# Attends placed inside the bursts of exps, and smaller groups of work between the steps of a scan

## The chip, the cores and the metric

The kernel runs on the eight cores of one Trainium2 chip. Every core does the same program on its own inputs: two cores share one of the four sequences, each computes the first layer and the recurrence for all 512 tokens, and in the later layers it finishes every second token. The metric is the device time of the slowest core in microseconds (us). The profile, and every row shown here, is of one execution, on its slowest core (core 6).

## The reference, cut to what matters

Four attention layers follow each other, x having 4 x 512 tokens of 128 features and the context 4 x 154 tokens:

```python
# L0: cross attention, 8 heads of 16; then a recurrence over the 512 tokens
x = residual + mha(layernorm(x), layernorm(ctx))
U = (layernorm(x) @ W_in.T + b_in) @ Bmat
s = silu(s @ A.T) + U[t]                  # for t = 0 ... 511, one after the other
x = x + states @ Cmat + (probs.mean(1) @ W_prog.T + b_prog)
# L1: cross attention, 16 heads of 8, then layernorm
# L2: causal self attention (L2S below), cross attention (L2X), MLP with gelu
# L3: causal attention, 16 heads of 64, on the context; output
```

## The kernel before, in words

**The scan.** The recurrence is the backbone. Each of its 511 steps is a product of one column on TensorE (kind "scan", the line in the tensor block that writes SCAN) and a silu on ScalarE (line 1252). The next product reads what the silu wrote, so a step cannot start before the step ahead of it has ended. All matrix products are issued through the helper at line 867.

**Batches.** 512 tokens are four batches of 128. When 128 tokens of the scan are done, that batch goes through state_out, L1 and the preparation of L2S, and two batches make a tile for L2S and L2X. All of it is put between the scan's steps.

**Who sets the order.** `make_plan` writes one list of steps, and every engine walks it in order, each doing its part. In the loop over t each scan step gets one slot: an item from `main` (the work of the batch that became ready) or from `aside_work` (keys and values of L3, later the first tile's L2S and L2X), or nothing (`None`). Up to t = 384 `main` goes first; behind it an item of `aside_work` goes first, and an empty slot of one list is filled by the other. TensorE does a slot's item between two products of the scan, with a warm matmul (one that nobody reads) ahead of it; a slot without work on TensorE has a longer one. `PAUSE` is 16 empty slots, in which the DMAs of an operand's split land.

**One attention batch.** `slow_maxima` puts in slots the products for the row maxima ("max", reduced on VectorE, line 1461), their negation and split ("negmax"), and the turning of the maxima into extra rows of the queries ("negmaxT": four small products into bank G1 for each half of the heads, then a cast on VectorE, line 1416). The second half waits for the first half's cast (`g1_free`). While the scan runs, all maxima share one bank.

**Bursts.** Exp and silu need different tables of ScalarE. So the scores of a batch and their exps (line 1231) are done in one slot, a burst: four warm or value products, then score after score with a warm matmul or a projection between them. A score needs its bank, one of two, to have been read by the exp two units ahead of it (`wait(pe, p_ready, st.u - 1)`). There are five: L0 of batches 1 to 3 together, L1 of batch 0, L1 of batch 1, L2S, and L1 of batch 2 joined with L2X. The step behind a burst holds four 512-column warm matmuls.

**Products.** `products` puts the attends (probabilities times values, in float32) into slots behind the burst, one unit's tile ("full", four products in strips of 32 rows) or one part of the 26 left-over keys ("left") in each; then VectorE copies the sum out (line 1477). "weigh" turns it back, VectorE divides by the sums (lines 1494 and 1495), "attendedT" turns it once more, and "back" multiplies by W_o, and VectorE adds to the residual (line 1527). weigh and back use bank G0, attendedT bank G1; each waits until VectorE has emptied its bank.

```python
    def products(layer, b):
        return [x for unit in layer.units(b) for x in attend(layer, b, unit)] + [None] + attended(layer, b) + \
            [back(layer, b, 1), None]
```

In L0, back and state_input (layer norm, turn, "u1", "u2") were done once for the three batches.

## Time and profile before

| what | value |
|---|---|
| median of 3 runs | 517.07 us (515.43 to 517.7) |
| the profiled execution | 515.12 us |
| its span, from the first to the last instruction | 513.0 us |
| TensorE, busy share of the span | 89% |
| ScalarE, busy share | 31% |
| VectorE, busy share | 37% |
| chain that ended last, share of TensorE | 80% |

TensorE's busy share counts the warm matmuls, so it says little; the scan's steps and what lengthens them are read from ScalarE's timeline, where each silu shows how long ScalarE sat idle ahead of it and who ended that.

### The profile page before, as it was taken

What the parts mean: (1) busy time and instruction counts of PE and PEld (TensorE: products, weight loads), DVE (VectorE), ACT (ScalarE), POOL (GpSimd) and SP (SyncE); (2) the same over time, 40 slices, a digit from 0 to 9 for tenths busy, and PEclk for the clock granted to TensorE, in tenths of its full rate; (3) what the DMA queues carried; (4) which work ended last, traced back from release to release, by engine and by line L of the source; (5) the groups of instructions that cost most, each with busy time, mean ns of one, the idle gap of its engine ahead of it and who ended that gap; (6) DMA issues with size and microseconds to landing.
All of it is one profiled execution on the core that took longest, in us unless ns stands there. A gap on an engine that the chain in (4) does not pass through costs nothing.

```text
span 513.0 us, 9544 instructions; the slowest of 8 cores (510.2 to 513.0 us)
## 1 busy us (share of the span) xinstructions
PE 458.1 (89%) x3767; PEld 256.2 (50%) x3767; DVE 192.1 (37%) x575; ACT 158.9 (31%) x631; POOL 28.2 (6%) x60
## 2 busy tenths in 40 slices
PE   1388999999999999999999899999777888689987
PEld 0143455554445544445555444565445534348775
DVE  2544155332232521233332245215345772532612
ACT  1012325322343233352225433633240024037020
POOL 2108200000000000000000000000000000000000
PEclk9998999999999999999999999999887998989999
DMA  4493100300100200000200020000100100000000
GB/s 113 94 270 133 48 1 6 73 3 1 31 1 1 64 15 11 22 1 1 51 13 1 3 62 1 1 2 1 32 0 2 31 1 1 1 2 1 0 7 6
DMA packets 24388, 14.23 MB, mean 28 GB/s; under 512 B 20786, under 2 KB 23346, under 8 KB 24082
## 3 DMA queue, kind: packets, MB, share of 16 engines
q1 hardware_dynamic: 24056, 12.89, 9.6%
q10 hardware_dynamic: 288, 0.73, 0.5%
q8 instruction: 31, 0.51, 0.4%
q14 instruction: 13, 0.11, 0.1%
HBM read 10.19 MB, written 3.42 MB: 27 GB/s over the span
## 4 chain that ended last, share of the span: by engine, by line
PE 80%; DVE 10%; ACT 4%; issue 3%; DMA 2%; POOL 1%; DVEq 0%; SPq 0%; POOLq 0%; ACTq 0%
PE bank L867 78%; DVE negmax L1461 2%; DMA residual<-in_x 2%; ACT probs L1231 1%; ACT L1252 1%; PE bank L1102 1%; PE bank L899 1%; POOL rstd L851 1%; PE bank L1117 1%; DVE normed L1334 1%; DVE stats L1320 0%; DVE attended L1477 0%; ACT L1231 0%; DVE parts L1280 0%; DVE L_attendedT L1545 0%
## 5 line engine op out<-in xcount | busy, mean ns | idle before, releaser
L867 PE MATMUL bank<-warm_columns,warm_weights 128*128 128x128 bf16 (+2 forms) x999 | 244.7, 311 | 4.5 <-ACT probs L1231 2.2
L867 PEld LDWEIGHTS bank<-states_and_inputs,params 128*65 128x65 f32 x1022 | 100.5, 135 | 127.0 <-ACT states_and_inputs L1252 117.2
L1252 ACT ACTIVATE states_and_inputs<-bank 64x1 f32<-64x1 f32 x511 | 83.9, 164 | 198.8 <-PE bank L867 198.7
L867 PE MATMUL bank<-states_and_inputs,params 128*65 128x1 f32 x1022 | 140.6, 207 | 0.9 <-ACT states_and_inputs L1252 0.6
L867 PEld LDWEIGHTS bank<-warm_columns,warm_weights 128*128 128x128 bf16 x999 | 89.5, 113 | 15.8 <-issue 8.6
L1461 DVE TENSOR_REDUCE negmax<-bank 128x2 f32<-128x320 f32 (+4 forms) x100 | 53.5, 548 | 70.3 <-PE bank L867 70.1
L1231 ACT ACTIVATE probs<-bank 128x512 f32<-128x512 f32 x64 | 37.0, 596 | 28.2 <-PE bank L867 27.7
L851 POOL TENSOR_TENSOR rstd<-rstd 128x1 f32<-128x1 f32 (+2 forms) x19 | 11.3, 592 | 424.0 <-DVE rstd L1325 424.0
L867 PE MATMUL bank<-L_queries,L_keys 102*128 102x128 bf16 (+4 forms) x224 | 24.2, 253 | 2.5 <-DVE L_queries L1416 1.9
L867 PE MATMUL bank<-L_keys,L_queries 96*128 96x160 bf16 (+2 forms) x96 | 24.8, 332 | 1.8 <-DVE negmax L1461 1.0
L867 PEld LDWEIGHTS bank<-L_queries,L_keys 102*128 102x128 bf16 (+4 forms) x224 | 18.0, 128 | 10.3 <-issue 3.0
L1477 DVE COPY attended<-bank 128x512 f32<-128x512 f32 (+1 forms) x10 | 5.8, 585 | 44.1 <-PE bank L867 44.1
L867 PE MATMUL bank<-consts 128*128 128x512 bf16 (+3 forms) x56 | 18.5, 330 | 0.0
L1416 DVE CAST L_queries<-bank 3x512 bf16<-3x512 f32 (+1 forms) x14 | 9.8, 697 | 15.3 <-PE bank L867 15.2
L867 PEld LDWEIGHTS bank<-L_keys,L_queries 96*128 96x128 bf16 (+1 forms) x96 | 11.2, 134 | 7.6 <-DVE negmax L1461 4.9
L1494 DVE RECIPROCAL reciprocals<-bank 128x16 f32<-128x16 f32 (+2 forms) x20 | 4.3, 217 | 26.8 <-PE bank L867 15.1
L1527 DVE TENSOR_TENSOR residual<-bank,residual 128x128 f32<-128x128 f32 (+1 forms) x10 | 3.2, 318 | 29.1 <-PE bank L867 29.1
L867 PE MATMUL bank<-L2S_queries,L2S_keys 102*128 102x128 bf16 x96 | 9.7, 228 | 2.2 <-DVE L2S_queries L1416 1.6
L1477 DVE COPY L_attended<-bank 128x512 f32<-128x512 f32 x2 | 1.4, 692 | 27.1 <-PE bank L867 27.1
L867 PE MATMUL bank<-normedT_own,params 128*128 128x128 f32 x56 | 9.9, 323 | 1.0 <-DVE residual L1527 0.5
L867 PE MATMUL bank<-consts,negmax_parts 128*6 128x128 bf16 (+2 forms) x98 | 10.0, 232 | 0.8 <-issue 0.4
L867 PE MATMUL bank<-probs,L_values 128*16 128x128 f32 (+1 forms) x192 | 10.5, 309 | 0.0
(170 smaller groups left out, 419.6 us busy)
## 6 DMA issues: line engine op xcount, KB each, us to landing
params<-in_params SPq DMA_DIRECT2D x1, 2125.0 KB, 16.7
parts_dram<-parts SPq DMA_DIRECT2D x10, 192.0 KB, 2.2
params<-in_params SPq DMA_DIRECT2D x1, 1670.0 KB, 11.0
L2S_keys<-parts_dram SPq DMA_DIRECT2D x8, 96.0 KB
parts_dram<-parts SPq DMA_DIRECT2D x3, 240.0 KB, 2.7
consts<-in_consts SPq DMA_DIRECT2D x1, 672.0 KB, 17.5
parts_dram<-parts SPq DMA_DIRECT2D x1, 576.0 KB, 3.2
L_queries<-parts_dram SPq DMA_DIRECT2D x1, 576.0 KB
```

The source lines that it names most:

```text
L851: nc.gpsimd.tensor_tensor(RS[0:p, 1, at:at + n], RS[0:p, 0, at:at + n], RS[0:p, 2, at:at + n], ALU.pow).then_inc(rstd_ready, 1)
L867: return nc.tensor.matmul(out, lhsT, rhs, start=start, stop=stop, skip_group_check=True)
L899: ins = nc.tensor.transpose(G0[:, b * C:(b + 1) * C], rows, ident())
L1102: ins = nc.tensor.transpose(G0[:, p * 128:(p + 1) * 128], OS[side][:, p * C:(p + 1) * C], ident())
L1117: nc.tensor.transpose(G1[:, 0:C], CTK[:, side, :], ident()).then_inc(g1_full, 1)
L1231: nc.scalar.activation(out, SBK[st.u % 2][:, 0:w], ACT.Exp).then_inc(p_ready, 1)
L1252: nc.scalar.activation(ZU[0:S, t:t + 1], SCAN[0:S, t:t + 1], ACT.Silu).then_inc(silu_ready, 1)
L1334: ins = nc.vector.tensor_scalar(out[0:p, first + b, :], src[0:p, first + b, :], MV[0:p, at + b, 0:1], RS[0:p, 1, at + b:at + b + 1], ALU.s ...
L1416: nc.vector.tensor_copy(*negmax_rows(st)).then_inc(g0_free if st.args[-1] else g1_free, 1)
L1461: nc.vector.tensor_reduce(NMX[:, slot, h0:h0 + n_h], MB[i][:, 0:n_h * n].rearrange("p (h n) -> p h n", h=n_h), AXX, ALU.max, negate=True). ...
L1477: nc.vector.tensor_copy(OS[side][:, 0:n], OB[i][:, 0:n]).then_inc(o_free, 1)
L1494: link(nc.vector.reciprocal(REC[:, 0:n], w[:, :, layer.hd]))
```

## The change

- In a burst, an attend stands behind a score of a later unit, where a warm matmul stood, the left parts in pairs; the last ones stand behind the last score. `products` has no attends any more. L0's burst has its own order, `first_burst`, with the first batch's weigh in it; batch 2 of L0 uses the aside bank and copy.
- The value products of L3 move: part 1 from behind the first L1 burst to the head of the second, part 2 from there to the head of L2S's.
- A turned maximum is two steps of two groups each, in two slots; VectorE's cast comes behind the second. A masked maximum (L2S) is two steps, product and mask, in two slots.
- L0's back and state_input are done batch by batch. Empty slots are added or taken away at some places, and the keys of L3 start at slot 204 instead of 198.

```diff
@@ -178,7 +178,7 @@
 
     def aside(layer, b):
 
-        return layer in (L2S, L2X) and b == 0
+        return layer in (L2S, L2X) and b == 0 or layer is L0 and b == 2
 
     def max_bank():
 
...
@@ -302,25 +302,33 @@
                 first, second = next((n for i, n in operands if i is None), (0, 0))
                 loaded = sorted({x for x in operands if x[0] is not None})
                 stacked = (loaded, first, 0) if m == 0 else ([], 0, second if m == len(layer.max_banks(b)) // 2 else 0)
+            masks = slow and layer.own_keys
             add("max", layer, b, m, stacked, *max_bank(), o_last[2],
-                needs["batch", layer.name, b] % SLOTS, mx=1, ba=int(m == 0))
-
-        def turned(half):
-
-            g0 = int(half and not scanning[0])
+                needs["batch", layer.name, b] % SLOTS, not masks, mx=int(not masks), ba=int(m == 0))
+            if masks:
+                needs["masked", b, m] = plan[-1].args[4]
+
+        def mask(m):
+            add("mask_max", layer, b, m, needs["masked", b, m], needs["batch", layer.name, b] % SLOTS, mx=1)
+
+        def turned(half, groups):
+
+            g0, last = int(half and not scanning[0]), int(groups[-1] == 3)
             add("negmaxT", layer, b, half, needs["batch", layer.name, b] % SLOTS, needs["nm", layer.name, b],
-                "dve" if g0 else by, g0, g0=g0, g1=1 - g0)
+                "dve" if g0 else by, g0, groups, g0=g0 * last, g1=(1 - g0) * last)
             needs["negmax", layer.name, b] = (count["g0"] if g0 else 0, count["g1"])
 
-        return [lambda m=m: one(m) for m in range(len(layer.max_banks(b)))] + [lambda: negate(layer, b), None, None] + \
-            [lambda half=half: turned(half) for half in range(1 if layer.wide else 2)]
+        n = len(layer.max_banks(b))
+        if slow:
+            pause = [nothing] if (layer, b) in ((L1, NB - 2), (L2X, 0)) else [None]
+            return [x for m in range(n) for x in [lambda m=m: one(m)] + ([lambda m=m: mask(m), None] if layer.own_keys else pause)] + \
+                [lambda: negate(layer, b), None, None, None, lambda: turned(0, (0, 1)), lambda: turned(0, (2, 3)), None,
+                 lambda: turned(1, (0, 1)), lambda: turned(1, (2, 3)), None, None]
+        return [lambda m=m: one(m) for m in range(n)] + [lambda: negate(layer, b), None, None] + \
+            [lambda half=half: turned(half, (0, 1, 2, 3)) for half in range(1 if layer.wide else 2)]
 
     def slow_maxima(layer, b):
-
-        n, items = len(layer.max_banks(b)), maxima(layer, b)
-        pause = [None] * 2 if layer.own_keys else [nothing] if (layer, b) in ((L1, NB - 2), (L2X, 0)) else [None]
-        return [x for item in items[:n] for x in [item] + pause] + items[n:n + 1] + [None] + items[n + 1:-1] + [None] + \
-            items[-1:] + [None, None]
+        return maxima(layer, b, slow=True)
 
     def score(layer, b, unit):
         def step():
...
@@ -439,21 +447,32 @@
     PAUSE = [None] * 16
     context_work = [lambda t=t: keys3(t) for t in range(E3 // 128)] + [later("left3")]
 
-    def burst(*batches, before=(), between=(), after=()):
-
-        scores, beside = [score(layer, b, unit) for layer, b in batches for unit in layer.units(b)], list(between)
-        items = [x for item in scores for x in [item, beside.pop(0) if beside else warm_between]]
-        return ("burst", list(before) + [warm] * (len(BURST_WARM) - len(before)) + items[:-1] + list(after))
+    def burst(*batches, before=(), beside=None, after=()):
+
+        units = [(layer, b, unit) for layer, b in batches for unit in layer.units(b)]
+        held, items, beside = [], [], beside or {}
+        for k, batch_unit in enumerate(units):
+            items.append(score(*batch_unit))
+            if k == len(units) - 1:
+                break
+            if held and held[0][0] < k:
+                items += held.pop(0)[1]
+            elif k not in beside:
+                items.append(warm_between)
+            items += beside.get(k, [])
+            parts = attend(*batch_unit)
+            held += [(k, parts[i:i + 2]) for i in range(0, len(parts), 2)]
+        return ("burst", list(before) + [warm] * (len(BURST_WARM) - len(before)) + items +
+                [x for _, parts in held for x in parts] + attend(*units[-1]) + list(after))
 
     JOIN = "join"
 
     def products(layer, b):
-        return [x for unit in layer.units(b) for x in attend(layer, b, unit)] + [None] + attended(layer, b) + \
-            [back(layer, b, 1), None]
+        return [None] + attended(layer, b) + [None, back(layer, b, 1), None]
 
     def into_self(b, by="dve"):
 
-        own = [None, None] + own_queries(b // PER_BATCH, by) if b % PER_BATCH == PER_BATCH - 1 else []
+        own = [None] * 4 + own_queries(b // PER_BATCH, by) if b % PER_BATCH == PER_BATCH - 1 else []
         return norm("x", b, 1) + [later("affine", b, xd=1)] + own_keys(b) + own
 
     def second(b, by="dve"):
...
@@ -462,24 +481,30 @@
 
     keys_1, (values_1, values_1_left), operand_3, keys_2x, (values_2x, values_2x_left) = \
         key_prep(L1, "dve")[0], value_prep(L1), later("operand", L3), key_prep(L2X, "dve")[0], value_prep(L2X)
-    first = PAUSE + [None] * 8 + [x for b in range(1, NB) for x in slow_maxima(L0, b)] + \
-        [burst(*[(L0, b) for b in range(1, NB)], before=[values_1],
-               between=[warm_between, values_1_left, warm_between, keys_1, warm_between, values_2x, keys_2x],
-               after=[values_2x_left, operand_3])] + \
-        [x for b in range(1, NB) for x in products(L0, b)[:-2]] + [back(L0, 1, rest), None] + state_input(1, rest)
-
-    wide_values = [dict(before=[lambda: values3(0)], after=[lambda: values3(1)]), dict(before=[lambda: values3(2)])]
+    def first_burst():
+
+        def of(b):
+            return [attend(L0, b, unit) for unit in L0.units(b)]
+        scores = [score(L0, b, unit) for b in range(1, NB) for unit in L0.units(b)]
+        gaps = [[values_1_left], of(1)[0], of(1)[1] + [keys_1], of(1)[2], of(2)[0] + [values_2x], of(2)[1], [keys_2x], of(2)[2]]
+        return ("burst", [values_1] + [warm] * 3 + [x for item, gap in zip(scores, gaps + [[]]) for x in [item] + gap] +
+                [attended(L0, 1)[1]] + [x for parts in of(3) for x in parts] + [values_2x_left, operand_3])
+
+    first = PAUSE + [None] * 6 + [x for b in range(1, NB) for x in slow_maxima(L0, b)] + [first_burst()] + \
+        [None] + attended(L0, 1)[2:] + [attended(L0, 2)[1], None] + attended(L0, 2)[3:] + [attended(L0, 3)[1], back(L0, 1, 1)] + \
+        attended(L0, 3)[3:] + [None, back(L0, 2, 1), back(L0, 3, 1)] + [x for b in range(1, NB) for x in state_input(b, 1)]
+    wide_values = [dict(before=[lambda: values3(0)]), dict(before=[lambda: values3(1)])]
 
     chunk = [first] + [second(b) + PAUSE + slow_maxima(L1, b) + [burst((L1, b), **wide_values[b]) if b < NB - 2 else JOIN] +
                        products(L1, b) + into_self(b) for b in range(NB - 1)]
 
-    tile = PAUSE + slow_maxima(L2S, 0) + [burst((L2S, 0))] + products(L2S, 0) + front(L2X, 0, 1, "dve") + \
+    tile = PAUSE + [None] * 3 + slow_maxima(L2S, 0) + [burst((L2S, 0), before=[lambda: values3(2)])] + products(L2S, 0) + front(L2X, 0, 1, "dve") + \
         [later("prebias", "L2Xbo", "o", 0, 1, xd=1)] + PAUSE + slow_maxima(L2X, 0) + [JOIN] + products(L2X, 0)
     JOINED = burst((L1, NB - 2), (L2X, 0))
     scanning[0] = True
     main, after_burst = [], False
 
-    aside_work = [(198 + 5 * i, item) for i, item in enumerate(context_work)]
+    aside_work = [(204 + 5 * i, item) for i, item in enumerate(context_work)]
     for t in range(1, T):
         if t % C == 0 or t == 1:
             main = main + chunk[t // C]
...
@@ -1005,14 +1030,21 @@
                     for h in range(0, n_h, together):
                         ins = mm(out[:, h:h + together, :], q_op(layer, h0 + h, b, STACK),
                                  all_keys(layer, h0 + h, together, n))
-                    if layer.masked(b):
+                    if layer.masked(b) and whole:
                         w = min(n, SPAN)
                         ins = mm(out[:, :, n - w:n], K("identb"), K("mask")[:, 0:w].unsqueeze(1).broadcast_to([128, n_h, w]),
                                  start=False)
-                    ins.then_inc(mx_full, 1)
+                    if whole:
+                        ins.then_inc(mx_full, 1)
+                elif k == "mask_max":
+                    layer, b, m, i, _ = st.args
+                    n, n_h = layer.max_keys(b), layer.max_banks(b)[m][1]
+                    w = min(n, SPAN)
+                    out = MB[i][:, 0:n_h * n].rearrange("p (h n) -> p h n", h=n_h)[:, :, n - w:n]
+                    mm(out, K("identb"), K("mask")[:, 0:w].unsqueeze(1).broadcast_to([128, n_h, w]), start=False).then_inc(mx_full, 1)
                 elif k == "negmaxT":
 
-                    layer, b, half, slot, negated, _, g0 = st.args
+                    layer, b, half, slot, negated, _, g0, groups = st.args
                     bank, full = (G0, g0_full) if g0 else (G1, g1_full)
                     pe.wait_ge(consts_in[0], 16)
                     pe.wait_ge(nm_ready, negated)
...
@@ -1024,10 +1056,11 @@
                         ins = mm(G1[:, 0:C], NM3[:, slot, :], K("identb"))
                     else:
                         n = 3 * layer.per_tile
-                        for j in range(4):
+                        for j in groups:
                             g = 4 * half + j
                             ins = mm(bank[STACK:STACK + n, j * C:(j + 1) * C], NM3[:, slot, n * g:n * (g + 1)], K("identb"))
-                    ins.then_inc(full, 1)
+                    if groups[-1] == 3:
+                        ins.then_inc(full, 1)
                 elif k == "score":
 
                     layer, b, unit, turned, new, slot, _, _ = st.args
...
@@ -1453,8 +1486,9 @@
                             r, o = slice(32 * j, 32 * j + KL), (HS3 + 1) * j
                             ins = nc.vector.tensor_copy(VL[L3][r, :, o:o + HS3], G0[r, 0:256].rearrange("p (k n) -> p k n", k=4))
                     ins.then_inc(g0_free, 1)
-                elif k == "max":
-                    layer, b, m, _, i, _, _, slot = st.args
+                elif k == "mask_max" or k == "max" and st.args[-1]:
+                    layer, b, m = st.args[:3]
+                    i, slot = (st.args[4], st.args[7]) if k == "max" else st.args[3:]
                     h0, n_h = layer.max_banks(b)[m]
                     n = layer.max_keys(b)
                     dve.wait_ge(mx_full, st.mx + 1)
```

The rest of the diff carries the new argument `groups` and the new kind `mask_max` through the blocks of TensorE, ScalarE and VectorE.

## Rows read from the trace of the kernel before

**Rows 1.** The page: its first line, and the granted clock in 40 equal slices.
```profile
span 513.0 us, 9544 instructions; the slowest of 8 cores (510.2 to 513.0 us)
...
PEclk9998999999999999999999999999887998989999
```
**Rows 2.** Line 1252, the silu: duration in ns (min/median/max), first and last start.
```profile
L1252 ACT ACTIVATE states_and_inputs<-bank x511: 164/164/167, 45.5 to 361.9; 64x1 f32<-64x1 f32 x171
```
**Rows 3.** Timeline of ScalarE, five silus: start us, us, instruction, idle before it.
```profile
59.98 0.16 ACT L1252 ACTIVATE states_and_inputs<-bank 64x1 f32<-64x1 f32 x1 [0.37 <-PE bank L867]
...
286.43 0.16 ACT L1252 ACTIVATE states_and_inputs<-bank 64x1 f32<-64x1 f32 x1 [0.52 <-PE bank L867]
...
64.36 0.16 ACT L1252 ACTIVATE states_and_inputs<-bank 64x1 f32<-64x1 f32 x1 [0.49 <-PE bank L867]
...
65.62 0.17 ACT L1252 ACTIVATE states_and_inputs<-bank 64x1 f32<-64x1 f32 x1 [0.57 <-PE bank L867]
...
259.07 0.16 ACT L1252 ACTIVATE states_and_inputs<-bank 64x1 f32<-64x1 f32 x1 [0.47 <-PE bank L867]
```
**Rows 4.** The same view: silus behind back, u1, a keys3, the back of L2S.
```profile
108.73 0.16 ACT L1252 ACTIVATE states_and_inputs<-bank 64x1 f32<-64x1 f32 x1 [0.70 <-PE bank L867]
...
115.71 0.16 ACT L1252 ACTIVATE states_and_inputs<-bank 64x1 f32<-64x1 f32 x1 [0.98 <-PE bank L867]
...
173.97 0.16 ACT L1252 ACTIVATE states_and_inputs<-bank 64x1 f32<-64x1 f32 x1 [0.93 <-PE bank L867]
...
295.24 0.17 ACT L1252 ACTIVATE states_and_inputs<-bank 64x1 f32<-64x1 f32 x1 [1.01 <-PE bank L867]
```
**Rows 5.** Busy by stretch (us, PE PEld DVE ACT POOL, clock, DMA, GB/s): three bursts.
```profile
83.26:90.96 7.70, 7.31 (x87) 4.58 (x86) 5.06 (x23) 7.03 (x13) 0.00 (x0) 1.00 0.14 34
...
277.09:285.22 8.13, 7.39 (x65) 3.81 (x63) 0.00 (x0) 7.40 (x11) 0.00 (x0) 1.00 0.01 3
327.21:335.54 8.33, 7.53 (x69) 4.02 (x67) 0.00 (x0) 8.27 (x13) 0.00 (x0) 1.00 0.00 1
```
**Rows 6.** Timeline of TensorE, second L1 burst: a score, a warm, the next score.
```profile
226.59 0.39 PE L867 MATMUL bank<-L_queries,L_keys 102*128 102x128 bf16 x4
226.81 0.38 PE L867 MATMUL bank<-warm_columns,warm_weights 128*128 128x512 bf16 x1
227.12 0.40 PE L867 MATMUL bank<-L_queries,L_keys 102*128 102x128 bf16 x4
```
**Rows 7.** Timeline of ScalarE, the same burst: its exps and the load of Silu's table.
```profile
226.47 0.60 ACT L1231 ACTIVATE probs_left<-bank 128x512 f32<-128x512 f32 x1 [0.21 <-PE bank L867]
227.01 2.23 ACT L1231 ACTIVATE probs<-bank 128x512 f32<-128x512 f32 x4
229.26 1.28 ACT L1252 ACT_TABLE_LOAD   x1
```
**Rows 8.** Timeline of TensorE, attends behind the scan: left part, score, attend, score.
```profile
454.02 1.11 PE L867 MATMUL bank<-probs_left,L2X_values_left 128*128 128x128 f32 x8
454.97 0.39 PE L867 MATMUL bank<-L2X_queries,L2X_keys 102*128 102x128 bf16 x4
455.29 0.41 PE L867 MATMUL bank<-probs,L2X_values 128*16 128x128 f32 x8
455.63 0.40 PE L867 MATMUL bank<-L2X_queries,L2X_keys 102*128 102x128 bf16 x4
```
**Rows 9.** Timeline of TensorE: the four transposes of the L2S weigh.
```profile
291.51 0.60 PE L1102 MATMUL bank<-params,L_attended 128*128 128x128 f32 x4
```
**Rows 10.** Timeline of VectorE: cast of turned maxima, weigh's product, split of keys_2x.
```profile
147.14 0.70 DVE L1416 CAST L_queries<-bank 6x512 bf16<-6x512 f32 x1 [2.01 <-PE bank L867]
...
292.44 0.29 DVE L1495 TENSOR_TENSOR attended_tok<-bank,reciprocals 128x128 f32<-128x128 f32 x1
...
88.67 0.31 DVE L1291 TENSOR_SCALAR projected<-bank 128x160 f32<-128x160 f32 x1
...
90.33 0.19 DVE L1280 COPY parts<-parts 128x160 bf16<-128x160 bf16 x1
```

16 lines of the change are left out of this document (8 added, 8 removed).

## The prediction, made before the changed kernel was run

> **What bounds the kernel now.** I read the page first: a span of 513.0 us, and TensorE's granted clock at 0.9 or more in each of the slices that hold the scan but its first and last [rows 1]. Then line 1252: 511 silus of 0.164 us from 45.5 to 361.9 us [rows 2]. They are one chain: a silu, a one-column product, the next silu. Then ScalarE's timeline. A step with little beside it takes 0.16 us of silu and 0.37 of waiting for TensorE, 0.53 us; any item that keeps TensorE longer shows as a wait over 0.37 [rows 3, 4]. So the scan is 511 such steps, plus what items add to single steps, plus five bursts, in which the silus stand still while ScalarE loads Exp, makes the probabilities and loads Silu again. The change works on the last two terms alone; what lies ahead of 45 us and behind 362 us is left as it is. A number of a step below is its slot, counted from the item lists; for the lists of before, the counts meet the silus whose waits are long.
>
> The bursts come next. TensorE is busy for 7.31 of 7.70 us in that of L0, 7.39 of 8.13 in that of L2S, 7.53 of 8.33 in the joint one [rows 5]. In each, warm matmuls are a part that attends can replace, but there is no large hole to be filled.
>
> **What the steps gain.** Attends leave 52 slots. 29 of them (all products with a full tile of keys but the first of L2S) wait 0.52 instead of 0.37 [rows 3]: 29 x 0.15 = 4.4 us. The left parts and the slot behind a burst add nothing, so they give nothing.
>
> Turned maxima: the first half of a batch waits 0.49, the second 0.57 [rows 3], 0.12 + 0.20 over eight batches = 2.6 us. In halves of two groups they should fit. The second half still waits for the cast of the first, 0.70 us [rows 10]; two slots later it is just free, so I leave 0.1 us for all. One place differs: after 444 the two lists alternate, and L1's first piece (447) follows L2X's second (446) by one slot, then 450 follows 449. Each waits for a cast of 0.70 and the way there and back, 0.4 (an estimate from the 0.37 that a plain step spends on two such ways): 1.1 against a slot of 0.53. Twice 0.55 is 1.1. Gain 2.6 - 1.2 = 1.4.
>
> Masks of L2S: eight maxima wait 0.47 [rows 3], 0.10 each, 0.8 us. With the mask in its own slot the reduce starts a slot later, and the next maximum comes two slots behind it: about 0.03 short, 0.2 in all. Gain 0.6.
>
> Back, u1 and u2 of three batches wait 0.70, 0.98 and (estimated like u1) 0.98: 0.33 + 0.61 + 0.61 = 1.55 [rows 4]. One by one each fits. But back1 (84) is now one slot behind a weigh and back3 (89) one behind back2, each waiting for VectorE to empty the same bank: from a weigh's first transpose at 291.51 to the end of its product, 292.73, are 1.22 us for sixteen heads [rows 9, 10]; for L0's eight I estimate 0.97, so 0.44 over a slot, and 0.31 behind a back. Gain 1.55 - 0.75 = 0.8.
>
> A keys3 waits 0.93 [rows 4] since its bank hangs on VectorE, which is at a split; at 204 the list starts behind that split. own_turn, which waits on a copy behind the same kind of split, now has two slots more; I estimate it like the keys3. 2 x 0.56 = 1.1, gained whole.
>
> L2S's back waits 1.01 [rows 4], 0.64 over, since L1's split stands ahead of its input on VectorE. After the change that split (392) stands ahead of the weigh (394), so the transpose at 396 is late: split and cast from 88.67 to 90.52 are 1.85 us for 160 columns [rows 10], some 1.7 for 128, then the prebias and the weigh's two operations. About 0.7. No gain.
>
> New stalls: behind the joint burst the two weighs stand at 459 and 460, the transposes at 461 and 462, the backs at 464 and 465. The second weigh waits for VectorE's part of the first: 1.27 against 0.63, 0.64; the transposes 0.5 and 0.25 in turn, the last back 0.3: 1.65 us. L2X's first maximum (425) follows L1's last (424): 0.2.
>
> Steps in all: 4.4 + 1.4 + 0.6 + 0.8 + 1.1 - 1.65 - 0.2 = 6.45 us gained.
>
> **What the bursts lose.** Prices: a score 0.22 and a warm 0.22 [rows 6]; a left part 0.95 / 4 = 0.24; a full attend 455.29 to 455.63, 0.34 [rows 8]. But it starts 0.32 behind its score, not 0.22: 0.09 more at each change from score to attend, so 0.43; without that 0.09 the walk below loses 6.4 us instead of 7.75. **A rule against the change**: the Trainium skill, TensorEngine Tiling (Array Packing), Key Properties, says that a change of the tiling mode drains TensorE, and the attends write 32-row strips where the scores fill the array. By that rule each attend between two scores pays such a change, and the trace agrees with its 0.09.
>
> The second L1 burst, step by step. The left exp ends at 227.07, and the third score starts 0.05 later, at 227.12 [rows 6, 7]. Now the left pair stands in its place, which needs that exp too: 0.475, so the score starts at 227.60 and its exp, 0.40 behind, at 228.0 instead of 227.57. From there TensorE sets the pace: 0.70 for a score with a left pair, 0.66 for one with a full attend, against 0.56 of exp [rows 7]. The last exp starts at 229.36 instead of 228.68: 0.7 lost. What is left over runs beside the load of Silu's table, 1.28 us [rows 7]. Its values3 piece becomes the 512-column one, 0.3 later start: 1.0. The first L1 burst: 0.7. Joint burst, ten units, by the same walk: 0.45 at the first pair, then seven intervals of 0.66 to 0.78, 4.9 us, where exps alone would need 3.9; so the last exp is 1.45 later, and the attends still held with the four warms are 0.2 too long for the load: 1.65. L2S, where score and mask take 0.44: 0.87 a unit instead of 0.66 over six, and 0.3 at the first: 1.6 with values3. L0, nine units: with attends beside three projections in the gaps, first to last score takes an estimated 6.2 us where it took 4.45, so the last exp is 1.75 later; then the last value product waits for the bank of the first weigh, which VectorE reaches only behind keys_2x's split, 88.67 to 90.52 now [rows 10] and 1.3 later then. Silu starts some 2.35 late, and the four warms push one more step by 0.45: 2.8. Together 0.7 + 1.0 + 1.65 + 1.6 + 2.8 = 7.75 us.
>
> Both ends: at best attends only replace warms, 0; at worst every attend adds its whole time less a warm: 30 x 0.43 + 22 x 0.24 - 28 x 0.22 = 12.0. I take 7.75, as the walk goes by rows of the same instructions.
>
> **Sum.** +7.75 - 6.45 = +1.3 us. The profiled execution took 515.12 us (its span and 2.1 around it) and becomes 516.4; it lies 1.95 below the median shown, 517.07, which becomes 518.4. A measurement of this kernel can tell about 0.5%, 2.6 us.
>
> Two moves cost nothing. The splits keep their order on SP's queue, so their DMAs only start some slots sooner or later, with PAUSE slots behind each; GpSimd's copy for L3's left keys moves by six slots and is read behind the scan. If that cover went, a maximum would wait for its operands' DMAs at the first slot behind PAUSE.
>
> **Rivals.** *A, faster:* VectorE's part is shorter in its new company and changes of mode cost nothing: the new stalls vanish (1.2 + 0.2 + 0.75 + 0.7 + 1.85 = 4.7) and the bursts lose 6.4. Net -4.7: 512.4. For it: several stalls are of some tenths, with slack unknown to 0.05. Against: the 0.09 stands in every score-attend pair of rows 8, and the waits at a shared bank are in the code. *B, slower:* in the bursts, attends sit in the one queue ahead of the score that the next exp needs. If each also waits for its own exp, its full time shows: 12.0 instead of 7.75, 522.6. It decides where the score behind an attend starts later than the exp ahead of it ends, in every unit. For it: already the first pair does so. Against: from the second unit on the needed exp is done. *C, slower:* TensorE idles a little before the first pair; the granted clock, full in these bursts [rows 5], falls there. A slice at 0.8 [rows 1] is 40% of 12.8 us at half rate, some 2.6 us: 521. *D:* the smaller groups do nothing, since halves of a batch still meet at the bank: 1.4 + 0.6 lost, 520.4.
>
> **How the numbers follow.** Forecast 0.58 (516 to 521, a sixth of it past 519.7), A 0.20, B 0.10, C 0.07, D 0.05. Faster by over 0.5%: 0.20. Slower: 0.10 + 0.07 + 0.05 + 0.09 of the forecast, 0.30 rounded. The rest, 0.50, within 0.5%. The range 512.5 to 522 takes in A's better half and stops short of B's centre, with some 0.17 left out.
>
> **What would show it.** Right: the bursts of L0, L2S and the joint one at about 10.05, 9.7 and 9.8 us, at clock 1.00, no wait over 0.40 at masks and turned maxima but for 447 and 450, three long waits behind the joint burst. Wrong: exps back to back in the bursts (A), a gap before each exp as long as an attend (B), a burst below clock 1.00 (C).

## The result, and the profile after

The changed kernel takes 525.63 us (median of 4 runs, 525.14 to 527.57) where the kernel before, on the same chip, takes 516.72: a ratio of 1.0181, 95% interval 1.0146 to 1.0216. It is 1.8% slower. The forecast was 518.4, its range ended at 522.0: the time lies above both. Two of the experiments below, e4 and e7, had one execution in ten that took over 1.5% longer than the fastest, and the medians leave these two executions out.

The page of the profile after answers to [rows 1]: its first line, and the granted clock in 40 slices.

```profile
span 523.7 us, 9581 instructions; the slowest of 8 cores (515.5 to 523.7 us)
...
PEclk9998999989999999789999999779996999989999
```

The span grew by 10.7 us, and the cores now lie 8.2 us apart where they lay 2.8. The clock row has holes inside the scan that were not there: 0.8 in slice 9, 0.7 and 0.8 in slices 17 and 18, 0.7 in 26 and 27. A granted clock of 1.00 is 2.4 GHz and 0.50 is 1.2 GHz; a value between them is a stretch that holds both. Below, the length of the scan is the start of the last silu less that of the first, read from ScalarE's timeline of every core. On the core of the page it went from 316.4 us [rows 2] to 328.0; the mean of eight cores went from 316.7 to 325.3. What lies ahead of the scan (45.5 us, now 45.7) and behind it (151.1, now 149.9) changed little on this core.

Now the bursts, which answer to [rows 5]. Busy time by stretch (us, PE, PEld, DVE, ACT, POOL, clock, DMA, GB/s), from the silu ahead of each burst to the one behind it: L0's, L2S's, the joint one.

```profile
85.07:95.10 10.03, 8.81 (x140) 6.21 (x140) 6.35 (x26) 7.25 (x13) 0.00 (x0) 1.00 0.10 26
283.05:292.82 9.77, 9.40 (x122) 4.34 (x123) 2.38 (x5) 7.51 (x11) 0.00 (x0) 1.00 0.01 2
330.71:341.43 10.72, 10.66 (x139) 6.51 (x137) 1.38 (x2) 8.71 (x14) 0.00 (x0) 0.89 0.01 2
```

The first two are within 0.1 us of the forecast (10.05 and 9.7). The third is 0.9 over its 9.8, and its clock is not 1.00. ScalarE's timeline of the second L1 burst, answering to [rows 7], shows the walk of the prediction:

```profile
232.96 0.60 ACT L1264 ACTIVATE probs_left<-bank 128x512 f32<-128x512 f32 x1 [0.50 <-PE bank L892]
233.50 0.60 ACT L1264 ACTIVATE probs<-bank 128x512 f32<-128x512 f32 x1
234.58 1.99 ACT L1264 ACTIVATE probs<-bank 128x512 f32<-128x512 f32 x3 [0.48 <-PE bank L892]
236.59 1.28 ACT L1285 ACT_TABLE_LOAD   x1
```

After the second exp ScalarE waits 0.48 us, since the score it needs stands behind the left pair; then three exps take 1.99, where four took 2.23 before.

Where did the clock fall? TensorE's timeline at the steps that wait: L0's transpose (slot 85), a maximum of L1 (279), L2S's transpose (396), the turned maxima (447 and 450), a weigh and a transpose behind the joint burst (start us, us, instruction, idle before it and what ended it):

```profile
102.06 0.33 PE L1150 MATMUL bank<-params,attended_tok 128*128 128x128 f32 x1 [0.66 <-DVE residual L1561]
...
214.56 0.30 PE L892 MATMUL bank<-L_keys,L_queries 96*128 96x320 bf16 x1 [0.88 <-DMA L_queries<-parts_dram]
...
296.11 0.33 PE L1150 MATMUL bank<-params,attended_tok 128*128 128x128 f32 x1 [0.94 <-DVE attended_tok L1529]
...
324.03 0.27 PE L892 MATMUL bank<-consts,negmax_parts 128*6 128x128 bf16 x2 [0.54 <-DVE L2X_queries L1449]
...
326.27 0.37 PE L892 MATMUL bank<-consts,negmax_parts 128*6 128x128 bf16 x2 [0.54 <-DVE L2X_queries L1449]
...
343.79 0.63 PE L1135 MATMUL bank<-params,attended 128*128 128x128 f32 x4 [0.57 <-DVE attended_tok L1529]
...
345.09 0.33 PE L1150 MATMUL bank<-params,attended_tok 128*128 128x128 f32 x1 [0.48 <-DVE attended_tok L1529]
```

And the stretches around them, in the columns of the bursts above:

```profile
99.94:104.40 4.46, 3.23 (x28) 1.97 (x26) 1.43 (x5) 0.98 (x6) 0.00 (x0) 1.00 0.29 57
104.43:107.85 3.42, 3.42 (x21) 2.28 (x22) 1.26 (x5) 0.66 (x4) 0.55 (x1) 0.50 0.01 0
...
214.96:224.00 9.04, 9.04 (x60) 4.88 (x59) 3.89 (x9) 2.46 (x15) 0.00 (x0) 0.62 0.00 0
...
310.00:322.85 12.85, 12.57 (x97) 5.90 (x96) 6.26 (x18) 3.77 (x23) 0.00 (x0) 1.00 0.01 1
322.85:325.63 2.78, 2.24 (x21) 1.23 (x20) 0.90 (x2) 0.66 (x4) 0.00 (x0) 1.00 0.00 0
325.63:330.71 5.08, 4.54 (x28) 2.46 (x28) 1.89 (x3) 0.98 (x6) 0.00 (x0) 0.57 0.00 0
330.71:335.00 4.29, 4.23 (x30) 2.35 (x29) 0.00 (x0) 3.00 (x5) 0.00 (x0) 0.72 0.01 4
...
341.43:346.30 4.87, 3.53 (x31) 2.41 (x30) 1.45 (x6) 0.98 (x7) 0.00 (x0) 1.00 0.02 5
346.30:350.50 4.20, 4.03 (x25) 2.70 (x24) 1.50 (x6) 0.98 (x6) 0.50 (x1) 0.56 0.00 0
```

Read them as pairs. TensorE waits 0.54 at 447 and 0.54 at 450, as the prediction said; in the stretch behind, the clock is 0.57, nearly all of it at 1.2 GHz, and the fall reaches into the joint burst. Every core shows it: 10.66 to 11.19 us for that burst. Behind the burst TensorE is busy for 3.53 of 4.87 us while weighs and transposes wait for VectorE, and again a stretch at 0.56 follows, on seven of the eight cores. Around L0's backs it is busy for 3.23 of 4.46 us, and 0.50 follows, on four of the eight. At 279 L1's second batch waits 0.88 for its operands' DMA, and 0.62 follows, on this core alone.

### The profile page after: what moved, and what is told of

Same layout as the page of the kernel before. It is cut to its first block, busy times and chain, and to the rows that moved or that the text cites. A ratio compares the mean times of both kernels' runs of the same rounds, so it can differ in the third digit from the quotient of the medians.

```text
span 523.7 us, 9581 instructions; the slowest of 8 cores (515.5 to 523.7 us)
## 1 busy us (share of the span) xinstructions
PE 464.4 (89%) x3771; PEld 259.4 (50%) x3771; DVE 195.0 (37%) x587; ACT 159.9 (31%) x631; POOL 28.9 (6%) x62
## 4 chain that ended last, share of the span: by engine, by line
PE 80%; DVE 10%; issue 3%; DMA 3%; ACT 2%; POOL 1%; SPq 0%; DVEq 0%; POOLq 0%; ACTq 0%
PE bank L892 77%; DVE negmax L1495 2%; DMA residual<-in_x 2%; PE bank L1135 1%; ACT probs L1264 1%; DMA L_queries<-parts_dram 1%; DMA parts_dram<-parts 1%; POOL rstd L876 1%; PE bank L924 1%; PE bank L1150 1%; ACT probs_left L1264 1%; DVE normed L1367 1%; DVE stats L1353 0%; DVE attended_tok L1529 0%; DVE reciprocals L1528 0%
## 5 line engine op out<-in xcount | busy, mean ns | idle before, releaser
L892 PE MATMUL bank<-warm_columns,warm_weights 128*128 128x512 bf16 (+2 forms) x995 | 246.6, 319 | 2.3 <-issue 2.1
L892 PEld LDWEIGHTS bank<-states_and_inputs,params 128*65 128x65 f32 x1022 | 104.9, 142 | 127.6 <-ACT states_and_inputs L1285 117.7
L892 PE MATMUL bank<-states_and_inputs,params 128*65 128x1 f32 x1022 | 142.7, 209 | 0.2
L1561 DVE TENSOR_TENSOR residual<-bank,residual 128x128 f32<-128x128 f32 x12 | 3.5, 291 | 40.9 <-PE bank L892 40.8
L892 PE MATMUL bank<-consts 128*128 128x512 bf16 (+3 forms) x56 | 18.2, 326 | 0.0
L892 PE MATMUL bank<-consts,negmax_parts 128*6 128x128 bf16 (+2 forms) x98 | 13.0, 238 | 1.8 <-DVE L2X_queries L1449 1.1
L1325 DVE TENSOR_SCALAR L_keys<-bank,params 64x160 f32<-64x160 f32 x16 | 6.1, 383 | 14.7 <-PE bank L892 14.6
L892 PEld LDWEIGHTS bank<-normedT_own,params 128*128 128x128 f32 x56 | 9.1, 231 | 2.7 <-ACT L_queries L1232 1.0
```

Of the source, the lines that this page charges most:

```text
L892: return nc.tensor.matmul(out, lhsT, rhs, start=start, stop=stop, skip_group_check=True)
L1325: return nc.vector.tensor_scalar(out, in_, scale, bias, ALU.mult, ALU.add)
```

## Experiments

Medians in us with the ratio to the kernel before (516.5 to 516.6 beside each set) and its 95% interval; the last column is the length of the scan, mean of eight cores, 316.7 before and 325.3 after.

| label | median | ratio | scan |
|---|---|---|---|
| e6_attends_alone | 519.84 | 1.0079 (1.0056 to 1.0102) | 320.7 |
| e5_groups_alone | 515.23 | 0.9979 (0.9964 to 0.9994) | 313.9 |
| e2_joint_spaced | 518.59 | 1.0049 (1.0024 to 1.0074) | 319.0 |
| e9_waits_filled | 523.01 | 1.0130 (1.0106 to 1.0154) | 323.8 |
| e10_turned_neighbours | 523.52 | 1.0136 (1.0103 to 1.0170) | 322.2 |
| e4_all_spaced | 517.82 | 1.0039 (1.0016 to 1.0062) | 317.5 |
| e7_attends_late | 517.51 | 1.0025 (1.0005 to 1.0045) | 317.4 |
| e8_best_of_both | 516.96 | 1.0010 (0.9983 to 1.0037) | 315.2 |
| e11_best_spaced | 511.75 | 0.9910 (0.9886 to 0.9933) | 312.9 |
| e12_change_spaced | 514.12 | 0.9952 (0.9935 to 0.9969) | 314.8 |

**The attends by themselves.** The kernel before with the changed bursts; the slots that attends leave are kept, empty:

```diff
     def products(layer, b):
-        return [x for unit in layer.units(b) for x in attend(layer, b, unit)] + [None] + attended(layer, b) + \
+        empty = [nothing] * sum(layer.packs if unit[0] == "left" else 1 for unit in layer.units(b))
+        return empty + [None] + attended(layer, b) + [back(layer, b, 1), None]
...
+    first = PAUSE + [None] * 8 + [x for b in range(1, NB) for x in slow_maxima(L0, b)] + [first_burst()] + \
+        [nothing] * 7 + attended(L0, 1)[2:] + [x for b in (2, 3) for x in products(L0, b)[:-2]] + ...
```

> The kernel before with one part of the change alone: the attends stand in the bursts, and the slots they leave stay empty, so that nothing else moves but L0's first weigh. By the prediction's own prices the bursts lose 7.75 us and the slots give back 4.4: some +3.5 us against the kernel before, 520.2 us, with the joint burst at 9.8 us and the granted clock full in it. Rival (every attend's full time shows): bursts lose 12.0, +7.6, 524.3 us. Rival (the bursts themselves make the granted clock fall): a joint burst of 10.5 us or more with the clock under 1.00 in it, and +5 us or more.

Measured: 3.3 us slower, the scan 3.9 longer. The bursts, each with the step behind it, lose 8.2 us where 7.75 was priced, so the slots give back 4.3, and on no core does the clock fall inside the scan. The joint burst, with nothing waiting ahead of it:

```profile
330.57:340.45 9.88, 9.49 (x139) 6.24 (x137) 1.38 (x2) 8.59 (x13) 0.00 (x0) 1.00 0.01 2
```

So the prices of the bursts were right within 0.5 us, the rival in which every attend shows its full time is out, and so is the one in which bursts lower the clock by themselves.

**The smaller groups by themselves**, in the kernel before, with L1's and L2X's turned maxima apart:

```diff
+            apart = [None] * (3 if layer is L2X else 0)
...
-        own = [None, None] + own_queries(b // PER_BATCH, by) if b % PER_BATCH == PER_BATCH - 1 else []
+        own = [None] * 4 + own_queries(b // PER_BATCH, by) if b % PER_BATCH == PER_BATCH - 1 else []
...
-    aside_work = [(198 + 5 * i, item) for i, item in enumerate(context_work)]
+    aside_work = [(209 + 5 * i, item) for i, item in enumerate(context_work)]
```

> The kernel before with only the smaller groups: turned maxima in halves of two groups (eight batches), masks in a slot of their own, keys3 behind the split, own_turn two slots later; attends stay in the slots, back and the state's input stay in groups of three, and L1's and L2X's turned maxima do not neighbour. By the prediction's terms 2.6 - 0.1, 0.8 - 0.2 and 1.1 are gained: 4.2 us less than the kernel before, 512.5 us. Rival (the smaller groups do nothing, since halves meet at one bank): within 1.2 us of the kernel before.

Measured: 1.3 us faster, the scan 2.8 shorter. The expected 4.2 was missed, by new neighbours of this list's own and by the clock behind one of them: on the core of its page L1's projection, now one slot behind a turned maximum, takes 1.51 instead of 0.53, a maximum of L1 four slots behind L2X's projection 1.00, and L2S's burst 8.68 instead of 8.13. That is 2.0 us on this core, and the clock is part of it: granted 0.91 in that burst. Four cores have such a fall (their bursts take 8.68 to 9.51); on the other four the projection takes 1.15, the burst 7.98, and the scan is 3.5 us shorter. The groups themselves behave as priced (a second half 0.62, a mask 0.53).

**The region of the joint burst.** Three kernels. The first takes L1's turned maxima and its weigh, transpose and back away from L2X's:

```diff
+            apart = [None] * (4 if (layer, b) == (L1, NB - 2) else 0)
...
-                [lambda: negate(layer, b), None, None, None, lambda: turned(0, (0, 1)), lambda: turned(0, (2, 3)), None,
+                [lambda: negate(layer, b), None, None, None] + apart + [lambda: turned(0, (0, 1)), ...
...
-        return [None] + attended(layer, b) + [None, back(layer, b, 1), None]
+        return [None] * (8 if (layer, b) == (L1, NB - 2) else 1) + attended(layer, b) + [None, back(layer, b, 1), None]
```

> The changed kernel with its lists around the joint burst spaced: L1's turned maxima stand behind both halves of L2X's, and L1's weigh behind L2X's back. If two waits for casts at 447 and 450 and the stalls of weighs, transposes and backs are what TensorE's clock answers to, then those waits (1.2 us), the half clock from there into the joint burst (0.6 in two steps, 0.9 in the burst) and the late dip around the transposes and backs (2.5 with their stalls) go together: some 4.5 to 5 us less than the changed kernel, 521 us, and the granted clock 1.00 from 318 to 345 us. Rival (the clock falls for what stands in the bursts, whatever stands ahead of them): only the stalls go, 2.8 us less, 522.8 us, and the granted clock still falls near the joint burst.

The second leaves the neighbours and their waits, and puts warm matmuls in front of the waiting product:

```diff
+        def filled_turn(groups):
+            if (layer, b) == (L1, NB - 2):
+                for _ in range(3):
+                    warm()
+            turned(0, groups)
```

> The changed kernel with three warm matmuls put into each of the two waits at 447 and 450, so that the stall stays and TensorE works in it. If idleness of TensorE lowers the clock there, the two steps still take about 1.1 us each, but the granted clock stays 1.00 up to the joint burst, steps 452 and 453 fall from 0.85 to 0.57 and the joint burst from 10.7 to 9.8: 1.5 us less than the changed kernel, 524.1 us. Rival (the clock falls for another reason): steps 452 and 453 stay at 0.85 and the burst at 10.7, and the time stays within 0.3 us or grows by what the warms add.

The third spaces only what stands behind the burst (the last line of the first diff alone):

> The changed kernel with only the weighs, transposes and backs behind the joint burst spaced; the turned maxima of L1 and L2X stay neighbours, with their waits at 447 and 450. If those waits bring the granted clock down, the fall is here too: half clock from about 321 us into the joint burst, which takes 10.7 us, 1.2 us of waits and 0.6 in 452 and 453: 2.7 to 3.4 us more than e2, 521.6 us, and no fall behind the joint burst. Rival (the late stalls are part of the same fall): clock full up to the joint burst, and the time of e2 plus 1.2 us.

Busy time by stretch, in this order: spaced (the turned maxima, the burst, what follows), filled (the two waits, the steps behind them, the burst), neighbours (the two waits, the steps behind them, the burst, what follows).

```profile
320.07:327.31 7.24, 7.21 (x61) 3.75 (x61) 2.79 (x4) 2.14 (x13) 0.00 (x0) 1.00 0.00 0
327.31:337.19 9.88, 9.49 (x139) 6.24 (x137) 1.38 (x2) 8.60 (x13) 0.00 (x0) 1.00 0.01 2
337.19:350.00 12.81, 12.81 (x105) 7.06 (x104) 4.86 (x18) 3.95 (x24) 1.10 (x2) 1.00 0.01 2
```

```profile
322.32:325.79 3.47, 3.47 (x27) 1.57 (x26) 1.40 (x3) 0.66 (x5) 0.00 (x0) 1.00 0.00 0
325.79:328.54 2.75, 2.74 (x23) 1.40 (x22) 1.18 (x2) 0.82 (x5) 0.00 (x0) 1.00 0.00 0
328.54:338.43 9.89, 9.50 (x139) 6.24 (x137) 1.38 (x2) 8.60 (x14) 0.00 (x0) 1.00 0.01 2
```

```profile
321.71:325.10 3.39, 2.31 (x21) 1.28 (x21) 1.39 (x3) 0.66 (x5) 0.00 (x0) 1.00 0.00 0
325.10:328.65 3.55, 3.54 (x23) 1.87 (x22) 1.18 (x2) 0.82 (x5) 0.00 (x0) 0.59 0.00 0
328.65:339.82 11.17, 11.17 (x139) 7.08 (x137) 1.38 (x2) 8.70 (x13) 0.00 (x0) 0.82 0.01 3
339.82:350.00 10.18, 10.18 (x85) 5.89 (x84) 3.25 (x12) 3.12 (x19) 0.55 (x1) 1.00 0.00 1
```

The filled kernel is the one to look at. Its two steps still take 1.19 and 1.20 us, so the stall is there; but TensorE is busy for 3.47 of 3.47 us, the clock stays 1.00, and the burst is 9.89 again. In the third kernel TensorE works 2.31 of 3.39 us in the same place; 0.59 follows, and 11.17. So it is the idleness in the waits, not the stall, the burst or the order of work, that brings the clock down here. The eight cores agree: from slot 441 to the end of the joint burst the changed kernel takes 21.1 to 22.0 us (mean 21.4), the third kernel the same (mean 21.5), the filled one 19.3 on every core, and the spaced one 18.2 (its two more plain steps taken off). The fall costs 2.1 us there, and the two waits themselves 1.1, as the prediction had priced them.

Behind the burst the two parts can be told apart as well. From slot 457 to 510 the third kernel takes 28.9 us on every core. The changed kernel takes 30.7 on core 5, the one core whose clock stays full there, and 31.5 to 32.4 on the others: 1.8 us for the waits, up to 1.7 more for the clock. Here only spacing was tried, which takes away the waits and the fall together; so was it for L0's backs below.

By scans, the spaced kernel is 6.3 us shorter than the changed one: the turned maxima with their clock are 3.2 of that (third against first), the weighs, transposes and backs with theirs 3.1 (changed against third). The filling gives back 1.5 of the whole scan and not 2.1, since the clock also falls behind L0's backs, on seven cores of that run and on four of the changed kernel's (slots 76 to 120: 27.3 us against 26.5). By medians the steps are larger (7.0 in all, 2.6 for the filling, 4.9 and 2.1 for the two parts), as a median is that of the slowest core, and the clock does not fall alike on all; that medians split 4.9 and 2.1 where scans split 3.2 and 3.1 stays open.

**The other neighbours**, added to the first of these three (whose four empty slots ahead of L1's turned maxima become five):

```diff
-    first = PAUSE + [None] * 6 + ...
+    first = PAUSE + [None] * 8 + ...
-        [None] + attended(L0, 1)[2:] + [attended(L0, 2)[1], None] + attended(L0, 2)[3:] + [attended(L0, 3)[1], back(L0, 1, 1)] + \
-        attended(L0, 3)[3:] + [None, back(L0, 2, 1), back(L0, 3, 1)] + [x for b in range(1, NB) for x in state_input(b, 1)]
+        [None] + attended(L0, 1)[2:] + [attended(L0, 2)[1], None] + attended(L0, 2)[3:] + [attended(L0, 3)[1], None] + \
+        [attended(L0, 3)[3], None, back(L0, 1, 1), None, back(L0, 2, 1), None, back(L0, 3, 1)] + \
+        [x for b in range(1, NB) for x in state_input(b, 1, [None])]
...
-    tile = PAUSE + [None] * 3 + slow_maxima(L2S, 0) + [burst((L2S, 0), before=[lambda: values3(2)])] + products(L2S, 0) + ...
+    tile = PAUSE + [None] * 3 + slow_maxima(L2S, 0) + [burst((L2S, 0), before=[lambda: values3(2)])] + [None] * 3 + products(L2S, 0) + ...
```

> The spaced kernel (e2) with the other neighbours apart as well: L0's third transpose ahead of the first back and the backs two slots apart, a slot more ahead of each u2, L2S's weigh three slots later, behind L1's split, L0's first maximum at slot 25 as before. If a shared bank and VectorE's queue are what these steps wait for, the backs at 84 and 89 (0.8 us), the transposes at 85 (0.65) and 396 (0.93), the three u2 (0.5) and L2X's first maximum (0.24) all go to 0.1 or less each: 3.0 us less than e2, 515.6 us, level with the kernel before. Rival (VectorE's own work in these stretches is too long for their slots, wherever the items stand): the waits move to the next items, and the time stays within 1 us of e2.

All of these waits went but the u2 (still 0.70 each: its own product keeps TensorE that long), and still the median fell by 0.8 us only. Five cores show why the steps were right: scans of 315.7 to 316.5 us, 2.5 to 3.3 under the mean of e2. Some 1.1 us of that is a term that the expectation did not count: the clock behind L0's backs, which falls on six cores of e2 and on none here. The other three cores are at 318.6, 319.0 and 322.5. The new list put a maximum at 414, four slots behind L2X's projection: 1.00 us on every core, and on those three half the clock from 417 to 419 on.

**The order in the bursts.** In e2, L1's first burst and L2S's get all attends behind the last score (lag 9), L1's second an attend two scores behind its own:

```diff
-            if held and held[0][0] < k:
+            if held and held[0][0] <= k - lag:
...
-    wide_values = [dict(before=[lambda: values3(0)]), dict(before=[lambda: values3(1)])]
+    wide_values = [dict(before=[lambda: values3(0)], lag=9), dict(before=[lambda: values3(1)], lag=2)]
```

> The spaced kernel (e2) with another order of attends in three bursts: L1's first has all attends behind its last score, with warms between the scores as before; in L1's second an attend stands two scores behind its own instead of one; L2S's has all attends behind its last score. If the price is the place in TensorE's queue ahead of the next score (the left pair waits for the left exp, later pairs make 0.66 to 0.70 of a unit whose exp takes 0.56), L1's first falls from 6.89 to 6.3 us, L1's second to 6.45, L2S's from 9.77 to 9.0: 1.8 us less than e2, 516.8 us. Rival (TensorE's work in sum sets a burst's length, in whatever order): all three within 0.15 us of 6.89, 6.89 and 9.77, and the time that of e2.

Measured: 6.28, 6.41 and 8.45 us, where the same attends one score behind their own made 6.89, 6.89 and 9.77. It is the place in the queue that costs; L2S's burst gains even more than expected. TensorE's timeline of L1's and L2S's bursts (start us, us, instruction) shows the reason: four left parts, four full attends; a mask, eight full attends, the next scan product.

```profile
156.04 1.11 PE L893 MATMUL bank<-probs_left,L_values_left 128*128 128x128 f32 x8
157.08 1.07 PE L893 MATMUL bank<-probs,L_values 128*16 128x128 f32 x32
158.08 0.28 PE L893 MATMUL bank<-states_and_inputs,params 128*65 128x1 f32 x2
...
284.05 0.38 PE L893 MATMUL bank<-consts 128*128 128x512 bf16 x1
284.36 1.94 PE L893 MATMUL bank<-probs,L2S_values 128*16 128x128 f32 x64
286.23 0.28 PE L893 MATMUL bank<-states_and_inputs,params 128*65 128x1 f32 x2
```

In a run, a full attend costs 1.00 / 4 = 0.25 and 1.87 / 8 = 0.23 us. The changed kernel's timeline has one between scores:

```profile
286.05 0.38 PE L892 MATMUL bank<-consts 128*128 128x512 bf16 x1
286.36 0.41 PE L892 MATMUL bank<-probs,L2S_values 128*16 128x128 f32 x8
286.71 0.40 PE L892 MATMUL bank<-L2S_queries,L2S_keys 102*128 102x128 bf16 x4
```

There it holds the queue for 0.35, and the mask ahead of it for 0.31 instead of the 0.22 that it has in front of a warm: 0.44 together, 0.2 more than in a run. The Trainium skill, TensorEngine Tiling (Array Packing), Key Properties, says that a change of the tiling mode drains TensorE; the trace agrees, with that 0.2 for the way in and out. The data type alone does not make it: in the second L1 burst of the changed kernel a pair of left parts, float32 too but without the strips, stands between scores as well.

```profile
234.15 0.39 PE L892 MATMUL bank<-L_queries,L_keys 102*128 102x128 bf16 x4
234.38 0.66 PE L892 MATMUL bank<-probs_left,L_values_left 128*128 128x128 f32 x4
234.88 0.39 PE L892 MATMUL bank<-L_queries,L_keys 102*128 102x128 bf16 x4
235.20 0.41 PE L892 MATMUL bank<-probs,L_values 128*16 128x128 f32 x8
```

The score ahead of the left pair takes 0.23 and the pair 0.50, 0.25 each, as in a run; the score ahead of the full attend takes 0.32. The bursts gain 2.4 us, but 1.0 of that goes back at once: the four warms behind a late burst hold the next step (0.95 behind L1's first, 1.17 behind L2S's, with L1's projection). With this step L1's first burst is 0.2 better than in e2, L1's second 0.5, L2S's 0.7. The scan is 1.6 us shorter than in e2, the median 1.1.

**Versions.** First a mix: smaller groups spaced as in e4, late attends where the Silu load hides them, all other attends in slots.

```diff
-    wide_values = [dict(before=[lambda: values3(0)]), dict(before=[lambda: values3(1)])]
+    wide_values = [dict(before=[lambda: values3(0)], lag=9), dict(before=[lambda: values3(1)], lag=9)]
...
-    JOINED = burst((L1, NB - 2), (L2X, 0))
+    JOINED = plain_burst((L1, NB - 2), (L2X, 0))
```

> Smaller groups for turned maxima and masks, keys3 behind the split, own_turn two slots later, L2S's weigh behind L1's split; attends of L1's first two bursts, of L2S's and of L0's first batch stand behind the last score, beside the load of Silu's table, all others in slots as before; no neighbours in the joint region; L0's back and state input in groups of three as before. Against the kernel before, steps gain 2.3 (turned maxima), 0.8, 1.0, 0.9 (L2S's transpose and back) and 2.5 (17 attends of a full tile), and four bursts lose some 2.1 to 2.5 in all: 5 us less, 511.5 us. Rival (an attend behind the last score costs its whole 0.34 or 0.24 us): four bursts lose 6 to 7 us, and the kernel is level with the one before.

Level with the kernel before: neither. The spans by core (us, mean granted clock) tell the two parts apart:

```profile
core 4: 516.9 us, clock 0.954
core 5: 506.8 us, clock 0.983
core 6: 514.6 us, clock 0.964
core 7: 509.3 us, clock 0.987
```

Core 5 has the expected gain and core 4 has not. On core 4, busy time by stretch behind the waits at 279 and 414:

```profile
214.60:224.00 9.40, 9.40 (x58) 5.23 (x57) 3.18 (x9) 2.45 (x15) 0.00 (x0) 0.50 0.00 0
...
308.00:316.00 8.00, 8.00 (x50) 4.47 (x49) 3.11 (x7) 2.02 (x13) 0.00 (x0) 0.50 0.01 2
```

0.50 is 1.2 GHz throughout. Cores whose step at 279 took 1.11, 1.37 and 1.39 us fell there, those at 0.73 to 0.88 did not, and neither did one at 1.20. So the last two kernels take those waits away, in the mix and in the whole change, with the lists behind them moved to keep their distances:

```diff
-    chunk = [first] + [second(b) + PAUSE + slow_maxima(L1, b) + ...
+    chunk = [first] + [second(b) + PAUSE + [None] * (0, 3, 4)[b] + slow_maxima(L1, b) + ...
...
-        return [later("state_out", b, 0), later("state_out", b, 1, g0=1), None] + front(L1, b, 1, by, raw=True) + \
+        return [later("state_out", b, 0), later("state_out", b, 1, g0=1), None] + [None] * (4 if b == 2 else 0) + front(...)
```

> The kernel of e8 with its last three neighbours apart: L1's second batch of maxima three slots later (282), behind the landing of its operands, L1's third three slots behind L2X's projection, L1's projection two slots further behind L2S's burst. The waits at 279 (0.2 to 0.9 us by core), 414 (0.47) and 392 (0.64) go. If those waits are what lowered the granted clock on some cores of e8 (spans of 507 to 517 us), every core now runs the scan at full clock, spans lie within 4 us of one another, and the time is that of e8's undisturbed cores less 1.2: 511 us, 5.5 less than the kernel before. Rival (the clock falls on some cores whatever stands in these slots): spans still differ by 8 us or more, and the time stays at 515 to 517 us.

> The whole change, attends in the bursts and every smaller group, with the same neighbours apart (e4 with e11's spacing). Theory: the scan is that of e4's undisturbed cores less 0.8 us, with the granted clock full on every core: bursts lose 7.5, steps gain 9.2, 514.8 us, 1.7 less than the kernel before. Rival (the clock falls on some cores whatever the spacing): 517 to 519 us as e4.

Measured: 511.75 us, 0.9% under the kernel before, and 514.12, 0.5% under it. In ScalarE's timelines of both, the plain step of 0.67 us that half the clock makes is left at the head of the scan alone, in at most its first four slots, and the scans of e11 lie within 0.7 us of one another. Its spans still lie 4.5 us apart, by what stands ahead of and behind the scan (cores 1 and 2 are the shortest and the longest of eight, 4 and 6 were the longest in e8):

```profile
core 1: 505.0 us, clock 0.986
core 2: 509.5 us, clock 0.977
...
core 4: 506.1 us, clock 0.990
...
core 6: 507.9 us, clock 0.983
```

So the change as a whole gains 0.5% where its pieces do not run into each other, and the mix 0.9%, which has no attends between scores and also keeps L0's backs and state input in groups of three; the two were not taken apart.

## Why the prediction was wrong

**Bursts, +7.75: right.** On the core of the page they lose 2.75 (L0, with 0.42 on the next step), 0.84, 1.13, 1.64 and 2.39 against the forecast 2.8, 0.7, 1.0, 1.6 and 1.65: 8.75, of which 0.8 is the clock in the joint one. Alone, in e6, the attends cost what the prices say.

**Attends, turned maxima, masks, keys3, own_turn: right.** The waits of [rows 3, 4] went. Left over are 0.09 in each first piece of a second half and 0.21 once behind the stretch at 279, about 0.9 in all for the forecast 0.1; masks left nothing instead of 0.2.

**Stalls of neighbours: right in place, too small in size.** Each one that was priced stood where the text put it, and the waits themselves had about the priced length: 1.1 at the turned maxima, 1.8 for 1.65 behind the joint burst, 0.8 for 0.75 at two of L0's backs. But the sum priced a stall by its wait alone, and the transpose at 85, the wait at 279 and the u2 were not priced. Silu to silu, over 0.531 us a step, on the core of the page:

| slots | forecast | measured |
|---|---|---|
| 447 to 455, turned maxima side by side | 1.1 | 2.54 |
| joint burst | 1.65 | 2.39 |
| 459 to 472, weighs, transposes, backs | 1.65 | 3.60 |
| 84 to 93, backs behind a weigh and a back | 0.75 | 2.38 |
| 279 to 298, maxima waiting for operands | 0 | 2.74 |
| 396, L2S's transpose | 0.7 | 0.93 |
| three u2 | 0 | 0.52 |

These and the turned maxima are about 10 of the 10.3 us by which the scan of this core missed its forecast.

**The step that failed is the clock.** The sum took each new stall for its wait alone. Rival C had the mechanism, a granted clock that falls where TensorE idles, with a chance of 0.07 and in the wrong place, inside the bursts, where [rows 5] show it full. The waits that the same text had just priced, two of 0.55 us at 447 and 450, were not asked what they do to it. So the sum held nothing for the clock behind any of them. For those two waits e9 shows what it costs, 2.1 us up to the end of the joint burst, twice the 1.1 that was priced. In all, an estimate from cores of the same run with and without each fall (and from e9 for the joint region) puts the clock at 6.3 of the 10.3 us that this core missed, and at some 4 of the 7.3 that the mean of eight cores missed: 2.1 in the joint region, 1.2 behind it, 0.6 at L0's backs, 0.2 behind 279. Most of the rest are waits that were put at nothing. The Trainium skill, TensorE: Matmul & The Clock Gate, A second HAM failure mode, tells of a kernel whose short idle times between groups of matmuls come often enough for the clock to go down and up again; the trace agrees as far as it goes, with 0.57 behind two waits of 0.54 us.

**Smaller misses.** "One by one each fits" was wrong for u2. Of the transpose behind back1 (85) only its neighbours were priced: VectorE adds the residual first, 0.66 of waiting. "Two moves cost nothing" named the wait that came, for a DMA at the first slot behind PAUSE, and gave it no price: at 279 it is 0.04 to 0.84 us by core, where the kernel before has none, and at 23 up to 1.0. That 355 no longer waits is the other side of it. Why the landings behind 261 came later, when neither that slot nor 279 moved, was not tried: e6 has the wait on four cores (up to 0.42), e5 and e7 on none.

**Rivals.** A (no stalls, changes of mode at no cost) and B (each attend in full) are out by e6 and the stalls above; D is out by e5 and e12. Open is why a wait of the same 1.00 us step at 414 lowered the clock on three cores of e4, one of e8 and not on the others.

## What to carry to other kernels

Where a tuned kernel keeps TensorE's clock up by filling its gaps, price a new wait as the wait plus the work that will run at half clock behind it, or fill it. When items are pulled together into the slots that others left, list for each pair which bank and which engine they share: the gain of smaller groups (2.8 us of scan in e5) is easily less than one such pair costs (3.2 at the turned maxima). And products in another tiling mode stand better in a run behind the last score than one by one between scores; count the step behind the burst too, which takes a part of that back (here 0.2 to 0.7 us were left of 0.6 to 1.3).

## What the runs showed of the hardware that was not expected

Two idle times of 0.54 us, 1.7 us apart, were followed by half the clock on all eight cores; filled with warm matmuls, by none. The stretch at 1.2 GHz then lasted much longer than the wait: some 7 us on the page's core, from slot 419 to 460 on one core of e4. Not every wait does it: in L0's burst TensorE waits 0.87 us for a weigh and works 8.81 of 10.03 us, and its clock is 1.00. Cores that run the same program differ in whether a single wait has this effect (three of eight at slot 414 of e4, at the same step of 1.00 us), and the time is that of the slowest of eight.

A full attend takes 0.23 to 0.25 us in a run and 0.44 between scores. Eight of them behind the last score of L2S lengthen the burst by 0.3 us and the step behind it by 0.6, and the four attends of one batch of L0 (two full, two left) lengthen its burst by nothing (7.69 against 7.70) and the next step by 0.1: they run beside the load of Silu's table, which takes 1.28.
